# A fused decoder layer: the order of work ahead of the cross-attention cycles

**Trace summary.** One profiled execution on the slowest core, in us unless ns is written; L12 is line 12 of the kernel. 1 busy time (PEld: TensorE's weight loads), 2 busy tenths in 40 slices (PEclk: granted clock), 3 DMA queues, 4 the chain that ended last, 5 costly groups with the idle time before them and its releaser, 6 DMA issues.

```text
span 109.0 us, 3675 instructions; the slowest of 8 cores (106.7 to 109.0 us)
## 1 busy us (share of the span) xinstructions
PE 93.5 (86%) x1615; PEld 72.4 (66%) x1615; DVE 63.3 (58%) x154; ACT 57.9 (53%) x98; POOL 15.5 (14%) x21
## 2 busy tenths in 40 slices
PE   6977599999984689989999999999979998996900
PEld 2332487788763477889899887989859975434900
DVE  4006930575384308268467999568583946695761
ACT  0026308273263239999959976976838742006500
POOL 8332234050002180000000000000000000260010
PEclk9999755999999999999999999999999999999998
DMA  1989999964926000000000000000000000000001
GB/s 52 242 194 311 293 271 335 351 253 107 334 91 191 0 0 0 6 6 0 9 0 6 0 6 6 0 6 0 6 0 6 6 0 0 0 0 6 0 0 42
DMA packets 2879, 8.55 MB, mean 78 GB/s; under 512 B 447, under 2 KB 1071, under 8 KB 2608
## 3 DMA queue, kind: packets, MB, share of 16 engines
q1 hardware_dynamic: 2792, 8.26, 25.0%
q10 hardware_dynamic: 72, 0.06, 0.2%
HBM read 8.20 MB, written 0.11 MB: 76 GB/s over the span
## 4 chain that ended last, share of the span: by engine, by line
PE 54%; ACT 12%; issue 12%; DVE 10%; DMA 6%; POOL 3%; POOLq 1%; DVEq 0%; ACTq 0%
PE SC L611 14%; PE SC L646 10%; PE SC L616 9%; PE A L669 8%; DMA first_sb<-in_first 6%; ACT P L839 5%; PE A L616 3%; POOL small L933 2%; ACT chi L815 1%; ACT kst L799 1%; PE A L611 1%; DVE qbd L999 1%; ACT L845 1%; ACT wup L822 1%; PE SC L513 1%
## 5 line engine op out<-in xcount | busy, mean ns | idle before, releaser
L839 ACT ACTIVATE P<-SC,mbias,mscale 125x896 f32<-125x896 f32 (+1 forms) x25 | 25.3, 1067 | 7.7 <-PE SC L646 7.7
L1125 DVE TENSOR_SCALAR P<-P 125x896 f32<-125x896 f32 (+1 forms) x25 | 15.2, 608 | 14.8 <-ACT P L839 14.8
L646 PE MATMUL SC<-qbd,kst 32*125 32x112 f32 x384 | 13.7, 278 | 2.9 <-DVE qbd L999 1.5
L646 PEld LDWEIGHTS SC<-qbd,kst 32*125 32x125 f32 x384 | 11.6, 183 | 5.2 <-issue 3.3
L669 PE MATMUL A<-P,v 125*32 125x56 f32 x768 | 12.2, 214 | 0.3 <-ACT v L802 0.3
L693 PE MATMUL SC<-warm_w 128*128 128x512 bf16 x38 | 11.0, 451 | 1.1 <-DVE warm_w L1002 1.1
L669 PEld LDWEIGHTS A<-P,v 125*32 125x32 f32 x768 | 10.4, 110 | 1.6 <-issue 0.4
L933 POOL TENSOR_TENSOR small<-small,neg_half 128x1 f32<-128x1 f32 x4 | 2.2, 553 | 61.4 <-DVE small L1185 53.8
L616 PE MATMUL SC<-wv_hi,chi 128*125 128x256 f32 x40 | 8.6, 305 | 0.6 <-ACT wv_hi L785 0.6
L802 ACT COPY v<-SC 125x256 f32<-125x256 f32 x20 | 7.1, 378 | 3.8 <-PE SC L616 3.4
L693 PEld LDWEIGHTS SC<-warm_w 128*128 128x128 bf16 x38 | 4.2, 113 | 6.7 <-issue 2.8
(11 more groups left out here) (190 smaller groups left out, 143.6 us busy)
## 6 DMA issues: line engine op xcount, KB each, us to landing
craw<-in_ctx_in SPq DMA_DIRECT2D x5, 500.0 KB, 9.0
up_raw<-in_w_up SPq DMA_DIRECT2D x1, 1024.0 KB, 12.0
down_raw<-in_w_down SPq DMA_DIRECT2D x1, 1024.0 KB, 14.8
first_sb<-in_first SPq DMA_DIRECT2D x1, 645.0 KB, 6.1
rl<-in_rows_late SPq DMA_DIRECT2D x1, 640.0 KB, 6.7
wo<-in_w_o SPq DMA_DIRECT2D x2, 256.0 KB, 8.4
half<-in_values SPq DMA_DIRECT2D x1, 506.0 KB, 7.7
wk_raw<-in_w_k SPq DMA_DIRECT2D x1, 256.0 KB, 8.6
```

Of the source, the lines that this page charges most:

```text
L646: mm = te.matmul(S[rg][0:CT, n:n + PAIR], kst[b][rows_g, r, CT * (i + h):CT * (i + h) + CT], qbd[rows_g, b, r, :, :], start=h == r == 0, s ...
L839: se.activation(o[:, g, :], S4[0:CT, g, n:n + HQ], ACT.Exp, bias=mbias[:, t:t + 1], scale=mscale[:, t:t + 1]).then_inc(p2_exp, 1)
L1125: ve.tensor_scalar(part, part, EXP_MAX, EXP_MIN, ALU.min, ALU.max).then_inc(p2_clip, 1)
```

**Old kernel.**

| what | value |
|---|---|
| time, median of 3 runs | 111.52 us (110.48 to 112.91) |
| profiled execution, its own time | 110.81 us |
| its span, slowest core | 109.0 us (cores 106.7 to 109.0) |
| busy: TensorE / VectorE / ScalarE / GpSimd | 86% / 58% / 53% / 14% |
| share of the chain that ended last: TensorE / ScalarE / VectorE / DMA | 54% / 12% / 10% / 6% |
| first weights and constants land | 6.79 us |
| first cross-attention scores start | 38.57 us |
| last scores start | 84.40 us |

**Reference program.**

```python
# x: [16, 56, 256]; ctx_2048: [16, 1500, 256]; mask: [16, 1500]
x = layernorm(x + attn(x))              # 16 heads of 16, 8 KV heads, rotary; keys kept: top 22 of 56 by
                                        # sigmoid(x @ Wr + br) for each head, softmax, @ Wo + bo
q = x @ Wq.T + bq                       # cross-attention
k = ctx @ Wk.T + bk; v = ctx @ Wv.T + bv
s = clip(q k / 4, -50, 50), masked keys at -50
x = layernorm(x + layernorm(rs * (softmax(s) v @ Wo.T + bo)) * ln_gamma + ln_beta)
h = silu(quant(rmsnorm(x)) @ ternary(W_up).T)
x = layernorm(x + gamma * (h @ ternary(W_down).T))
```

**Modification.** The constants and the routing weights leave the first transfer and become a transfer of their own behind it. ScalarE runs an exponential of a small tile first. TensorE takes queries and keys ahead of the routing, then 6 filler matmuls (`WARM_LOAD`); there are 14 instead of 12 at the start. VectorE does the rotation ahead of the sigmoid steps. The high part of the first half chunk is copied by GpSimd instead of ScalarE. The block-diagonal self-attention values and the cross-attention queries are each written by two engines, from two banks. The pieces are dealt out anew: 16 ahead of the cycles, and one instead of two in cycles 1, 2, 5 and 6; the sums of the up weights' magnitudes go from the cycles to the part ahead of them. Chunk 3 is loaded ahead of four other transfers.

```diff
-BEFORE = 12
-LATE = (2,) * CYCLES
-UP_MAGNITUDES = (0, 0, 2, 2)
-DOWN_MAGNITUDES = (0, 0, 1, 1)
-HIGHS = {3: 1, 4: 4, 5: 6}
-LOWS = {3: 2, 4: 5, 5: 7}
+BEFORE = 16
+LATE = (2, 1, 1, 2, 2, 1, 1, 2, 2, 2, 2, 2)
+DOWN_MAGNITUDES = (0, 1, 1, 2)
+HIGHS = {4: 2, 5: 6}
+LOWS = {3: 0, 4: 3, 5: 7}
...
-WARM_FIRST, WARM_OUT, WARM_NORM = 12, 3, 23
+WARM_FIRST, WARM_LOAD, WARM_OUT, WARM_NORM = 14, 6, 3, 23
...
             sp.dma_start(first_sb[:, :], first).then_inc(first_in, 16)
+            sp.dma_start(consts_sb[:, :], consts).then_inc(consts_in, 16)
...
             keep_warm(S[0], WARM_FIRST)
+            queries_keys()
             route()
-            queries_keys()
+            keep_warm(S[0], WARM_LOAD)
             parts(0, 2, (0,))
             turn_queries_keys()
-            parts(0, 2, (1,))
             parts(2, 4, (0,))
+            parts(0, 4, (1,))
             self_scores()
             parts(0, 2, (2,))
-            parts(2, 4, (1,))
             parts(4, 6, (0,))
+            parts(2, 4, (2,))
             masks()
-            parts(2, 4, (2,))
             parts(4, 6, (1, 2))
-            parts(6, 8, range(2))
+            parts(6, 8, range(3))
             self_values()
             turn_exponentials()
             parts(8, 10, range(2))
             self_products()
-            parts(6, 8, (2,))
             turn_reciprocals()
             parts(8, 10, (2,))
+            pieces(10, 11)
             self_project()
-            pieces(10, 11)
+            pieces(11, 14)
             turn_rows()
-            pieces(11, BEFORE)
+            pieces(14, 15)
             cross_queries()
+            pieces(15, BEFORE)
...
+            se.activation(table[:, :], neg_half[:, :], ACT.Exp)
             se.wait_ge(set_cols, 1)
             se.wait_ge(route_ready, 1)
             se.activation(er[:, :], S[3][0:SLOT, 0:SLOT], ACT.Exp, bias=nbr[0:SLOT, :], scale=-1.0).then_inc(er_ready, 1)
-            first_high(0)
             split_weights(0)
+            se.wait_ge(half_in[1], 16)
+            se.copy(chi[:, 0, 1, :, :], c0_raw[1]).then_inc(chi0_ready[1], 1)
             se.wait_ge(qT_ready, 1)
             se.copy(qT[:, :, :].rearrange("p j n -> p (j n)"), S[0][:, 0:256]).then_inc(qT_copied, 1)
-            first_high(1)
-            take_pieces(0, 2)
             split_weights(1)
             split_high(1)
-            take_pieces(2, 4)
+            take_pieces(0, 4)
+            split_high(2)
...
+            split_high(3)
+            take_pieces(10, 11)
+            for part in range(2):
+                magnitudes(part)
+            take_pieces(11, 13)
+            magnitudes(2)
+            take_pieces(13, 14)
             se.wait_ge(x1T_ready, 1)
             se.copy(x1T[:, :, :].rearrange("p j n -> p (j n)"), S[2][:, 0:256]).then_inc(x1T_copied, 1)
-            take_pieces(11, BEFORE)
+            magnitudes(3)
+            take_pieces(14, 15)
+            src = S[0][:, 0:128].rearrange("p (b q) -> p b q", b=B)[:, :, 0:SEQ]
+            se.wait_ge(q2_ready, 2)
+            for e in range(2):
+                se.activation(qbd[:, :, 1, e, :], src, ACT.Identity, bias=kc[:, C_BQ2H + e:C_BQ2H + e + 1],
+                              scale=kc[:, C_HALF + e:C_HALF + e + 1]).then_inc(qbd_ready[1], 1)
+            take_pieces(15, BEFORE)
...
-            ge.wait_ge(first_in, 16)
+            ge.wait_ge(consts_in, 16)
             ge.tensor_copy(sel[:, :, :], spread(dh, 2, SLOT)).then_inc(sel_ready, 1)
+            ge.wait_ge(half_in[0], 16)
+            ge.tensor_copy(chi[:, 0, 0, :, :], c0_raw[0]).then_inc(chi0_ready[0], 1)
             weights_low(0)
```

More of the change, by code:

```diff
@@ L53 @@
 HC = CH // 2
-BEFORE = 12
-LATE = (2,) * CYCLES
-UP_MAGNITUDES = (0, 0, 2, 2)
-DOWN_MAGNITUDES = (0, 0, 1, 1)
-HIGHS = {3: 1, 4: 4, 5: 6}
-LOWS = {3: 2, 4: 5, 5: 7}
-SUMS_AT = 3
-TERNARY_AT = (3, 4, 4, 5, 6, 6, 9, 10)
-FINISH_AT = (8, 9)
-LATE_ROWS_AT = 10
-WARM_FIRST, WARM_OUT, WARM_NORM = 12, 3, 23
+BEFORE = 16
[3 more added lines that the diff above has]
+LOWS = {3: 0, 4: 3, 5: 7}
+SUMS_AT = 3
+TERNARY_AT = (4, 5, 5, 6, 6, 9, 9, 10)
+FINISH_AT = (7, 8)
+LATE_ROWS_AT = 3
+GAIN_AT = 8
+WARM_FIRST, WARM_LOAD, WARM_OUT, WARM_NORM = 14, 6, 3, 23
 SCALE = float(HD) ** -0.5
@@ L79 @@
 R_BO2, R_LNG, R_LNB, R_NW, R_FG, R_LATE = 0, 256, 512, 768, 1024, 1280
[L82 to L88, removed]
+K_ID, K_DH, K_COS, K_SIN = 0, 128, 144, 160
+C_BQ2, C_BK2, C_BV2, C_BR, C_RS = 176, 178, 180, 182, 183
+C_HALF, C_BQ2H = 184, 186
+K_ALL = 188
+F_QK, F_ALL = KD * 128, KD * 512
 H_ALL = KD * D + KD * HC
@@ L97, in spread, with build @@
     return ap.to_broadcast(shape)
-def build(nc, x, first, values_0, ctx_0b, w_k, w_v1, ctx_in, mask, w_o, w_q2, w_o2, w_up, w_down,
+def build(nc, x, first, consts, values_0, ctx_0b, w_k, w_v1, ctx_in, mask, w_o, w_q2, w_o2, w_up, w_down,
           rows_early, rows_late, out):
@@ L116, in build @@
         S4 = SC[:, 0:2, :, :].rearrange("p s a n -> p (s a) n")
-        first_sb = sb("first_sb", [128, F_ALL])
-        kc = first_sb[:, F_KC:F_ALL]
+        consts_sb = sb("consts_sb", [128, KD * 32 + K_ALL])
+        w1r = consts_sb[:, 0:KD * 32].rearrange("p (k n) -> p k n", k=KD)
+        kc = consts_sb[:, KD * 32:KD * 32 + K_ALL]
         ident = kc[:, K_ID:K_ID + 128]
-        d8 = kc[:, K_D8:K_D8 + 8]
         d2 = kc[:, C_HALF:C_HALF + 2]
-        dj = kc[:, K_DJ:K_DJ + 2]
         dh = kc[0:SLOT, K_DH:K_DH + 16]
@@ L168, in early @@
                 return lent.enter_context(nc.sbuf_tensor(name, shape, dt))
+            first_sb = early("first_sb", [128, F_ALL])
             half0 = early("half0", [128, H_ALL])
@@ L202, in build @@
             mv1 = early("mv1", [128, 2])
+            table = early("table", [128, 1])
             eps1 = early("eps1", [128, 1])
@@ L205, in build @@
         xTt = first_sb[:, 0:F_QK].rearrange("p (k n) -> p k n", k=KD)
-        w1 = first_sb[:, F_QK:F_R].rearrange("p (k n) -> p k n", k=KD)
-        w1r = first_sb[:, F_R:F_KC].rearrange("p (k n) -> p k n", k=KD)
+        w1 = first_sb[:, F_QK:F_ALL].rearrange("p (k n) -> p k n", k=KD)
         wv_raw = half0[:, 0:KD * D]
@@ L239, in build @@
         first_in = sem("first_in")
+        consts_in = sem("consts_in")
         brow_in = sem("brow_in")
@@ L285, in build @@
         sel_ready = sem("sel_ready")
-        vbd_ready = sem("vbd_ready")
+        vbd_ready = [sem(f"vbd_ready{j}") for j in range(2)]
         qT_ready = sem("qT_ready")
@@ L325, in build @@
         v_ready = sem("v_ready")
-        qbd_ready = sem("qbd_ready")
+        qbd_ready = [sem(f"qbd_ready{k}") for k in range(KD)]
         s2_ready = sem("s2_ready")
@@ L432, in _ @@
             sp.dma_start(re[:, :], rows_early[R_BO1:R_BO1 + D].partition_broadcast(128)).then_inc(re_in, 16)
+            chunk(3)
             sp.dma_start(wq2[:, :, :], w_q2).then_inc(wq2_in, 16)
@@ L436, in _ @@
             sp.dma_start(down_raw[:, :], w_down).then_inc(down_in, 16)
-            chunk(3)
             chunk(4)
@@ L448, in _, with queries_keys @@
         def _(te):
+            def queries_keys():
+                te.wait_ge(first_in, 16)
+                for k in range(KD):
+                    te.matmul(S[2][:, 0:384], xTt[:, k, :], w1[:, k, :], start=k == 0, stop=False)
+                te.wait_ge(set_ones, 1)
+                te.wait_ge(brow_in, 16)
+                te.matmul(S[2][:, 0:384], ones[0:1, :], brow[0:1, 0:384], start=False, stop=True).then_inc(qk_ready, 1)
             def route():
-                te.wait_ge(first_in, 16)
+                te.wait_ge(consts_in, 16)
                 for b in range(B):
@@ L456, in route @@
                 mm.then_inc(route_ready, 1)
[L458 to L464, removed]
             def turn_queries_keys():
@@ L510, in self_values @@
                 for b in range(B):
-                    for k in range(KD):
+                    for k in range(KD + 1):
                         for j in range(2):
[L513 to L517, removed]
+                            o = S[3 - j][SLOT * j:SLOT * j + SLOT, 128 * b:128 * b + 128]
+                            if k < KD:
+                                te.matmul(o, xTt[:, k, SLOT * b:SLOT * b + SLOT], wv1[:, k, :], start=k == 0, stop=False)
+                            else:
+                                mm = te.matmul(o, ones[0:1, 0:SLOT], brow[0:1, R_BV1:R_BO1], start=False, stop=True)
                 mm.then_inc(v1_ready, 1)
@@ L529, in self_products @@
             def self_products():
-                te.wait_ge(vbd_ready, 2)
+                for j in range(2):
+                    te.wait_ge(vbd_ready[j], 1)
                 te.wait_ge(pTa_copied, 1)
@@ L569, in cross_queries @@
                     for k in range(KD):
-                        mm = te.matmul(S[3][:, 128 * j:128 * j + 128], wq2[:, k, 128 * j:128 * j + 128],
+                        mm = te.matmul(S[3 - 3 * j][:, 0:128], wq2[:, k, 128 * j:128 * j + 128],
```

(79 more changed lines are left out.)

**Forecast.** It took a latency chain as the bound up to the first cross-attention scores, then TensorE. Ahead, -6.1 + 3.5 + 2.5 + 1.0 + 0.5 = 1.4 us; with 4.2 us in the cycles, 5.6 gained: 105.9 us, between 103.2 and 108.8.

**After the run.** The kernel now needs 5.0% less time.

| what | before | after |
|---|---|---|
| time, median | 111.0 us (4 runs) | 105.19 us (4 runs) |
| ratio, 95% interval | | 0.9495 [0.9397, 0.9592] |
| span of the slowest core | 109.0 us | 103.2 us |
| first matmul on input data, that core | 6.84 us | 6.85 us |
| first scores start, that core | 38.57 us | 36.60 us |

The 5.8 us of the span come from two places: the scores start 1.97 us earlier although four more pieces precede them, and the cycles are 3.86 us shorter. Behind the last scores the time is the same.

What follows compares the result with a forecast made beforehand.

Steps and rivals of the forecast that it cites:

- The mechanism of the cycles: Cycles after the first cross-attention scores: three of four key pairs go, 3 x (5.0 - 3.6) = 4.2 us gained.
- the idle time that the pieces fill: Ahead of the scores: TensorE waits of 1.42 and 1.48 us plus some 0.6 us take in pieces, 3.5 us.
- the clock: Ahead of the scores, 12 to 20 us at granted clock 0.57: up to 3.4 us lost, 2.5 us counted back.
- the floor of scores and exponentials: In the cycles: next scores wait for both exponentials, so no cycle falls below about 1.14 + 2.10 + 0.2 = 3.4 us.
- The price ahead: Ahead of the scores: two key and two value pieces cost 4.6 us, six filler matmuls perhaps 1.5 us.
- signs of a slower kernel: Clock still falls and three key pieces delay the normalized rows' turn: 112.6 us; slower by over 2% given 0.04.
- the fillers' part: Behind the routing: six fillers cost perhaps 1.5 us and, with earlier queries and rotation, close gaps, 2.5 us back together.
- the table load and sigmoid steps: Ahead of the scores: both leave the way of the rotation, about 1 us gained.
- the queries: Ahead of the scores: queries shared by two engines, 0.5 us gained.

**Why the prediction was right.**

**The time.** Forecast were 105.9 us and a range of 103.2 to 108.8; measured were 105.19 us. The forecast split the gain into 4.2 us in the cycles and 1.4 us ahead of the first scores; the two traces show 3.86 and 1.97 us. The mechanism of the cycles holds. That the part ahead came out so near is in part luck: the filler matmuls (matmuls on nothing that keep TensorE busy) were priced 1.5 us too high, the idle time that the pieces fill and the clock about 0.6 and 0.5 us too well.

**The main cause.** The gain is 5.6 us by the ratio 0.9495, and more of it comes from the faster front, the part ahead of the first scores, than from the new deal of the pieces (which piece is done when). With the new front and the old deal the kernel took 107.21 us, ratio 0.9682 [0.9633, 0.9731], a gain of 3.5 us; the new deal on top takes it to 105.2 us, 2.0 us more. Of the new front about 2.0 us are the clock and 1.65 us shorter waits, as the traces below show. With the new deal and the old front it took 109.33 us, ratio 0.9866 [0.9781, 0.995], a gain of 1.5 us. 3.5 and 1.5 add up to the whole within the intervals, though both runs hold the earlier load of chunk 3 and the earlier split of chunk 2.

**The cycles.** The prediction said that a cycle with two key pieces takes 5.0 us, that three of the four go, and that cycles with one key piece meet the floor of scores and exponentials at 3.4 us. They take 3.55 to 3.65 us, and first to last scores fell from 45.83 to 41.97 us. With the old deal put back it was 45.82 us. This step was right.

**The price ahead.** The prediction set 3.5 us of filled idle time against 4.6 us of pieces. With the old deal put back the scores started 1.88 us earlier, or 1.66 us counted from the first matmul on input data, so 2.7 to 2.9 us of the 4.56 were free. The term was oversized: a run of three key pieces between the self projection and the turn of the rows (4.1 us) is longer than the normalization that it covers, and delays the turn. The prediction had this delay among the signs of a slower kernel; it came, without the fall of the clock that it was paired with. VectorE had the normalized rows by 31.77 us, and TensorE came to them at 33.23 us:

```profile
31.36 0.41 DVE L1100 TENSOR_SCALAR x<-y,mv,rstd 128x256 f32<-128x256 f32 x1 [0.45 <-POOL rstd L952]
```

**The clock.** The prediction counted 2.5 us back from the stretch that ran at 0.57 of the full clock, that is in good part at 1.2 instead of 2.4 GHz. It was about 2 us. In the kernel before, one core held its clock, core 3; its first matmul on input data came at 6.82 us and its scores at 36.56 us, against 6.84 and 38.57 us on the slowest core. With six filler matmuls alone put into the kernel before all cores held 1.00 in the profiled execution and the slowest started its scores at 36.45 us; the time fell by 1.3 us, ratio 0.9884 [0.9758, 1.001], an interval that just takes in no change. What TensorE of the slowest core did ahead of the fall: it stood idle 0.74, 0.57 and 1.14 us between 6 and 12 us. The Trainium skill ("TensorE: Matmul & The Clock Gate", section "What's actually happening") says that the throttled state is the default and activity releases it; the granted clock here agrees, 0.50 from 14 to 18 us on that core and 1.00 on all cores once fillers took the idle time.

Idle time alone does not say which core falls, though. The core that held its clock stood idle longer than the slowest one, 1.41, 0.69 and 1.01 us (TensorE's timeline and a window of core 3, kernel before):

```profile
6.82 0.42 PE L454 MATMUL SC<-first_sb 128*32 128x64 f32 x8 [1.41 <-DMA first_sb<-in_first]
...
10.26 0.70 PE L616 MATMUL SC<-wv_hi,chi 128*125 128x256 f32 x4 [0.69 <-ACT wv_hi L785]
11.98 0.44 PE L470 MATMUL SC<-first_sb,qkr 128*128 128x128 f32 x2 [1.01 <-DVE qkr L1023]
...
36.56 1.14 PE L646 MATMUL SC<-qbd,kst 32*125 32x112 f32 x32 [1.48 <-DVE qbd L999]
```

```profile
12.00:20.00 8.00, 6.88 (x97) 5.57 (x98) 4.08 (x15) 3.96 (x9) 2.54 (x2) 1.00 0.93 295
```

What decides it stays open.

**The step that failed: the fillers' part.** The prediction gave the six fillers behind the routing a share in holding the clock and a cost of 1.5 us. In the changed kernel they do neither: without the six the time is 105.2 us and the clock 1.00 on all cores. Without the two added at the start as well, it is 105.05 us on another chip, and the clock falls on three of eight cores, which costs them about 0.7 us ahead of their scores; so those at the start may hold something. The new order has less idle time to fill: one gap of 1.08 us behind the routing. That alone does not explain the held clock: with only the table load taken off the chain of the kernel before, four cores stood idle 1.1 us in one piece, then 0.48 us, and fell to 0.79. Which part of the order holds the clock was not settled.

**The rest of the front.** From the first matmul on input data to the scores the core of the kernel before that held its clock takes 29.74 us, and the new front with the old deal 28.09 us, so about 1.65 us of the front are not the clock. The self projection starts 28.47 - 27.42 = 1.05 us earlier, of which 0.19 us is data that came earlier; the residual sum follows the projection's start by 1.14 instead of 1.40 us, since the split of chunk 2 no longer stands ahead of it on VectorE; and the scores wait 0.96 instead of 1.48 us for the queries, now written by two engines. These are read from traces, and make up the 1.65 us; no run took them apart. The prediction had 1.0 us for the table load and sigmoid steps and 0.5 us for the queries. The table load taken off the chain alone gave 1.3 us, ratio 0.9883 [0.9832, 0.9934]. The Trainium skill ("ScalarE: Activation LUTs", section "What ACT_TABLE_LOAD costs") gives 1283 ns for it; the trace of the kernel before shows 1.28 us between the routing and the rotation.

Counted so on the slowest cores, the part ahead of the scores was 31.73 us before and is 29.75 us now, the 29.74 us that the old front took at full clock. The rest of the front just pays for the four pieces, and what is gained ahead is the clock.

**What to carry to other kernels.**

Work moved out of a loop into a latency-bound front is free only as far as the gaps there are open: compare the length of each moved block with the wait it is to cover, here 4.1 us of pieces against 2.5 us from the end of the projection to the normalized rows. A granted clock below 1 on most cores and 1.00 on one gives the price of the clock without an experiment, since the cores run the same program; count each from its first data, which here set TensorE to work between 5.19 and 6.84 us. Before filler matmuls are kept, take them out once: after the reordering the six behind the routing bought nothing.

**What was not expected of the hardware.**

Some of VectorE's SBUF operations stretch when GpSimd is at work. In the changed kernel an addition of one on 64x64 elements took 1.28 us, where it took 0.19 before, and the low part of the first half chunk 1.26 instead of 0.67, both while GpSimd ran its subtractions from 10.52 to 13.23 us. The reciprocal between the two did not stretch: 0.50 us, as before. The timelines of VectorE and GpSimd after:

```profile
10.30 0.56 DVE L1047 TENSOR_TENSOR qkr<-qkr,rcos 128x384 f32<-128x384 f32 x1
10.78 1.28 DVE L994 TENSOR_SCALAR er<-er 64x64 f32<-64x64 f32 x1
12.09 0.50 DVE L996 RECIPROCAL sg<-er 64x56 f32<-64x56 f32 x1
12.51 1.26 DVE L1050 TENSOR_TENSOR clo<-half,chi 128x500 fp32r<-128x500 f32 x1
13.70 0.38 DVE L1053 TENSOR_TENSOR kbd<-SC,consts_sb 128x224 f32<-128x224 f32 x1
```

```profile
10.52 1.48 POOL L933 TENSOR_TENSOR wv_lo<-half,wv_hi 128x512 fp32r<-128x512 f32 x1 [0.81 <-ACT wv_hi L790]
11.96 1.27 POOL L943 TENSOR_TENSOR clo<-half,chi 128x500 fp32r<-128x500 f32 x1
```

The last row of VectorE is what the self-attention scores read; they start at 14.17 us, 0.09 us after it ends, and TensorE stood idle 0.92 us ahead of them. The stretched operations end shortly after a GpSimd instruction does, as if they had waited for it. With only the table load taken off the chain this shows best, since one operation meets GpSimd on some cores and not on others: the last step of the rotation took 1.25, 0.96, 1.35 and 0.63 us on four cores, each time ending 0.41 or 0.42 us after GpSimd's subtraction, and 0.56 us on the four where that had ended before it began. The Trainium skill ("SBUF — State Buffer", section "SBUF: two separate sides") describes a port pair that VectorE, in a two-port mode or with two SBUF inputs, shares with GpSimd, held for a whole instruction while the other blocks; these rows agree with it. No run here took GpSimd's work away, so what this wait is worth stays open.
